# Graph attention on Trainium2: SyncE carries one chunk in four turns instead of one in two

**Trace summary.** How to read it: one execution, slowest core, us unless ns; L and a number is a source line. 1 busy time by engine, 2 the same in 40 slices (tenths; PEclk the granted TensorE clock), 3 DMA queues, 4 the chain that set the end, 5 groups by cost and what they waited for, 6 DMA issues and landing times. The chain is left out here.

```text
span 3924.8 us, 88671 instructions
## 1 busy us (share of the span) xinstructions
PE 3288.4 (84%) x14349; PEld 2581.7 (66%) x14350; DVE 3216.9 (82%) x15820; ACT 2261.6 (58%) x12343; POOL 2917.9 (74%) x3066
## 2 busy tenths in 40 slices
PE   5788888888888888888875998999898898988997
PEld 3566666666666666666664777777777777777776
DVE  7888888888888888888884878888888888788885
ACT  5455555555555555555541766666666666666663
POOL 6777777777777777777775777777777777777776
PEclk8555555555555555555556877776777777778778
DMA  4222222222222222222223333333232333333232
GB/s 127 57 62 62 62 62 63 62 61 63 62 63 62 62 63 63 61 62 61 64 57 118 94 78 79 80 79 80 76 82 75 80 79 78 80 77 82 75 82 65
DMA packets 192497, 284.62 MB, mean 73 GB/s; under 512 B 84865, under 2 KB 137447, under 8 KB 187748
## 3 DMA queue, kind: packets, MB, share of 16 engines
q0 software_dynamic: 97088, 202.29, 21.7%
q1 hardware_dynamic: 90452, 40.70, 4.2%
q10 hardware_dynamic: 4840, 40.55, 3.4%
HBM read 264.60 MB, written 15.70 MB: 71 GB/s over the span
## 5 line engine op out<-in xcount | busy, mean ns | idle before, releaser
L63 POOL DMA_INDIRECT ae_xg<-table,ae_idx x1592 | 1506.3, 946 | 492.4 <-issue 489.9
L63 POOL DMA_INDIRECT ce_xg<-table,ce_idx x1442 | 1372.5, 952 | 446.5 <-issue 432.1
L1765 DVE COPY ce_held<-sums 128x4 uint8 x10320 | 832.9, 196 | 159.1 <-issue 141.1
L1637 ACT COPY ce_held<-sums 128x4 uint8 x8944 | 904.3, 189 | 72.6 <-issue 61.0
L1158 PE MATMUL ae_ps_k<-ae_xg,ae_e 128*96 128x129 f32 x3224 | 881.9, 432 | 0.0
L1158 PEld LDWEIGHTS ae_ps_k<-ae_xg,ae_e 128*96 128x96 f32 x3224 | 689.2, 277 | 126.5 <-issue 117.0
L1672 PE MATMUL ce_ring<-ce_fw,ce_hid 128*128 128x128 f32 x3228 | 601.1, 358 | 90.0 <-DVE ce_msg L1801 89.9
L1672 PEld LDWEIGHTS ce_ring<-ce_fw,ce_hid 128*128 128x128 f32 x3228 | 560.2, 267 | 134.9 <-DVE ce_msg L1801 111.8
L1070 ACT ACTIVATE ae_upper<-ring 128x576 f32<-128x576 f32 x269 | 175.2, 651 | 676.2 <-DVE ring L1335 676.2
L1703 PE MATMUL ce_ps_h<-ce_ea,ce_fw 50*128 50x384 f32 x1076 | 496.2, 588 | 30.9 <-DMA ce_ea<-in_edge_attr 29.9
L1681 PEld LDWEIGHTS ce_ring<-ce_hot,ce_msg 128*128 128x128 f32 x3224 | 484.8, 235 | 2.3 <-DVE ce_msg L1801 1.9
(11 more groups left out here) (193 smaller groups left out, 3849.7 us busy)
## 6 DMA issues: line engine op xcount, KB each, us to landing
ce_stage<-table SPq DMA_DIRECT2D x2688, 0.5 KB
ae_stage<-table SPq DMA_DIRECT2D x2560, 0.5 KB
ce_ea<-in_edge_attr ACTq DMA_DIRECT2D x88, 450.0 KB
ae_xg<-table,ae_idx POOLq DMA_INDIRECT x1592
ce_xg<-table,ce_idx POOLq DMA_INDIRECT x1442
sums<-in_x SPq DMA_DIRECT2D x7, 448.0 KB, 4.3
sums<-features SPq DMA_DIRECT2D x1, 3136.0 KB
table<-sums SPq DMA_DIRECT2D x6, 462.0 KB, 3.7
```

What stands on the lines that cost most here:

```text
L63: eng.indirect_dma_start(out=out, out_offset=None, in_=table[:, :], in_offset=bass.IndirectOffsetOnAxis(ap=idx, axis=0)).then_inc(done, 16)
L1637: one = nc.scalar.copy(held_bytes[:, 4 * (m * P + k):4 * (m * P + k) + 4], by_byte[:, bass.ds(start, 4)])
L1765: one = nc.vector.tensor_copy(held_bytes[:, 4 * (m * P + k):4 * (m * P + k) + 4], by_byte[:, bass.ds(start, 4)])
```

**Starting point.**

| what | before |
|---|---|
| time, median of 3 runs | 3926.41 us |
| profiled execution | 3926.62 us |
| its span | 3924.8 us |
| PE busy | 3288.4 us (84%) |
| DVE busy | 3216.9 us (82%) |
| ACT busy | 2261.6 us (58%) |
| POOL busy | 2917.9 us (74%) |
| gathers of the attention, GpSimd | 1592, 946 ns each |
| gathers of the convolution, GpSimd | 1442, 952 ns each |
| row DMAs of the attention, SyncE | 2560 |

**Task.**

```python
def attention(x, src, dst, edge_type, node_type, emb_table, W, att_src, att_dst, bias):
    x = x + emb_table[node_type]
    for t in range(3):
        xw = x @ W[t]
        a_s, a_d = xw @ att_src[t], xw @ att_dst[t]
        e_raw = leaky_relu(a_s[src] + a_d[dst], 0.2)          # gathered by source: one row for each edge
        m = maximum(segment_max(where(mask, e_raw, -inf), dst), e_self)
        w_edge = where(mask, exp(e_raw - m[dst]), 0)
        num = segment_sum(w_edge[:, None] * xw[src], dst) + w_self[:, None] * xw
        out += num / denom[:, None] + bias[t]
def convolution(x, src, dst, edge_attr, ...):
    filters = silu(edge_attr @ fW1 + fb1) @ fW2 + fb2
    aggregated = segment_sum((x[src] @ dW + db) * filters, dst)
    return x + silu(aggregated @ uW1 + ub1) @ uW2 + ub2
h = relu(layernorm(x)); x = x + attention(h, ...)
h = relu(layernorm(x)); return x + convolution(h, ...)
```

**Modification.** The number of turns that SyncE has for one chunk is raised from two to four, and the number of carried chunks is lowered from twenty to ten. SyncE then fetches 32 rows a turn instead of 64, and GpSimd gathers whole units in slot 4 of ten turns in which it left out a chunk before. The carried chunks still end at turn 40.

```diff
 LOAD = 3
 LOADS = SL // LOAD
-ATTENTION = Pace(2, 20)
+ATTENTION = Pace(4, 10)
```

**After the run.** New time over old: 1.0036, so close to no change.

| what | before | after |
|---|---|---|
| time, median of 8 runs | 3926.37 us (3923.76 to 3931.92) | 3940.75 us (3937.59 to 3944.34) |
| profiled execution | 3926.62 us | 3937.1 us |
| its span | 3924.8 us | 3935.3 us |
| gathers of the attention, GpSimd | 1592 | 1602 |
| row DMAs of the attention, SyncE | 2560 | 1280 |

The change made the kernel slower by 14.4 us: a ratio of 1.0036, with a 95% interval of 1.0025 to 1.0047, which is 10 to 18 us. The time lies inside the predicted range of 3934 to 3944 us. The profiled execution after is the fastest of all that were taken of this kernel, so its span shows 10.5 us of the 14.4.

What follows compares the result with a forecast made beforehand. The prediction took GpSimd's stream of gathers to bound the attention. Ten more gathers at 1.25 us add 12.5 us to 3926.4 us, with nothing for SyncE's relief: 3939 us, range 3934 to 3944 us for 8 times in 10.

Steps and rivals of the forecast that it cites:

- GpSimd's stream of gathers bounds the attention: Attention, 100 to 1850 us: GpSimd is almost never held back by TensorE, VectorE waits 114.2 us; one gather takes 1.25 us.
- SyncE's relief is worth nothing: SyncE in the attention: 1280 fewer row DMAs save about 290 us of issuing, off the path, since SyncE already waits 664.7 us.
- Fewer row DMAs don't make a gather cheaper: Attention's gathers: SyncE's rows don't slow them; the pace behind the last row DMA is the same 1.25 us.
- the strongest way to a time that is not slower: Roughly 1500 gathers beside the row traffic: halving it makes each 1% (0.0125 us) cheaper, 19 us back, time 3920 us.
- The sum: 10 x 1.25 = 12.5 us and nothing else: Whole kernel: ten more attention gathers at 1.25 us add 12.5 us on the path, nothing given back; 3938.9 us.

**Why the prediction was right.**

The main cause is that the attention runs at the pace of GpSimd's gathers, and that the change gave GpSimd ten more of them at 1.25 us each. With the change the kernel took 14.4 us more (3940.75 for 3926.37 us); with ten gathers left out of the changed kernel, its halved row traffic and its loops kept, 2.5 us more were left, with an interval of -1 to 6 us. With 16 gathers more than before instead of ten it took 21.7 us more.

1. *GpSimd's stream of gathers bounds the attention.* Right. Before the change GpSimd started a gather every 1.25 us, with pauses of 0.3 us that nothing of another engine prolonged, while VectorE waited 114 us for gathers between 100 and 1850 us. With 1592, 1602 and 1608 gathers the first and the last lay 1986.2, 1999.1 and 2006.4 us apart: 20.2 us for sixteen, 1.26 us each. What sets the pace is the issuing on GpSimd, not the rows' way to the tile. The Trainium skill says in "Perfetto Trace Analysis", section "DMA Instruction — SWDGE (GPSIMD)", that the profiler ends such an instruction when GpSimd has written the descriptors, not when the data has moved. The profiles agree: a gather took 0.944 us on GpSimd, and with each row fetched in two halves the gathers' data landed 2.4 to 3.5 us after the issue, while the next gather had been started 1.25 us after it.

2. *SyncE's relief is worth nothing.* Right. SyncE's wait for gathers in the attention went from 665 to 1223 us, 558 us more. The prediction had put SyncE's saving at 290 us, 1280 row DMAs at 0.227 us, which is too low: a stretch of 32 rows in the trace of the kernel before takes 11.54 us, 0.36 us a row, and even that makes 462 us only. What makes up the rest wasn't looked into. It is of no weight for the time, since all of it went into waiting. With every row fetched in two halves, 2560 DMAs again, SyncE waited 703 us and the kernel took 14.1 us more than before, as the change does. So this engine, which waited for the bottleneck, turned saved work into more waiting.

3. *Fewer row DMAs don't make a gather cheaper.* Right, though on thin ground. The opposite, 1% on each gather, was the strongest way to a time that is not slower. Against it the prediction set the pace behind the last row DMA, 33 gathers in 40 us and 57 in 70; but one gather more or less at the edge of such a stretch is 2 to 3%, so they couldn't exclude 1%. The later profiles do. Those of before and after did differ, 947 for 944 ns, but by the same amount in the convolution, and the kernel before showed 944 ns in a second execution on another chip. On the two chips of the experiments a gather followed the last after 1.248 to 1.249 us, pauses included, with 2560, 1280 and 512 rows.

4. *The sum: 10 x 1.25 = 12.5 us and nothing else.* Right in its main term: on one and the same chip 1986.6 us between the first and the last gather became 1999.1 us with ten more, 12.5 us. But the sum left a term out. At the end of the attention GpSimd's drain takes 10.4 us or more in every kernel with the changed pace and 6.9 us in both profiles of the kernel before; SyncE waits there for the others 2.8 to 3.8 us instead of 0.2 us. That is some 3 us on the path: the convolution's first gather starts 1.1 us behind the barrier before the change as after it. It lines up with what the runs show above 1.25 us a gather: +2.5 us for no gather more, 14.1 - 12.5 = 1.6 us for ten and 21.7 - 20.0 = 1.7 us for sixteen. Each of these is smaller than its own uncertainty; the waits in the traces carry the point. With this term the sum is about 15.5 us, and 14.4 were measured, with an interval of 10 to 18. Why the drain is longer stays open: GpSimd's loop written two turns long again left it at 10.4 us.

**What to carry to other kernels.**

Price a shift of work between engines by the engine that is waited for: ask for its period, pauses and loop ends included (1.25 us here, where the busy time alone says 0.95), and multiply by the number of instructions that it gains. Work taken from an engine that already waits for that one was worth nothing here; it showed up as wait. And before a small difference between two profiles is read as contention, look for it in a stretch that the change doesn't touch, and in a second profile of the same kernel.

**What the runs showed of the hardware.**

A gather's median length on GpSimd differed between two executions of the same kernel: 947 ns in one profile of the kernel before and 944 ns in the other, and in the five of the other kernels, in both phases alike. Over the 3034 gathers of this kernel 3 ns are 9 us. The kernel before took 3926.4 us in one comparison and 3917.5 and 3917.0 us on the two chips of the experiments, 9 us less; that the gathers make this difference fits, but only one profile shows it.

GpSimd's drain at the end of a block differs between programs that end the block with the same operation. It starts with its engine's last operation, an addition of 2.1 us, and lasts 6.9 us in the kernel before (two profiles) and 10.4 or 11.3 us in the five with the changed pace, which do the same there. What sets it was not found. In the kernel before it costs nothing, since SyncE, which waits for its stores to land, comes last to the barrier.
